# The second layer's A of a two-layer LoRA kernel gathered by rank rows and turned on TensorE, and w0's second block placed earlier

**Profile.** One profiled execution on the slowest core, in us unless ns is written; L12 is line 12 of the kernel. 1 busy time (PEld: TensorE's weight loads), 2 busy tenths in 40 slices (PEclk: granted clock), 3 DMA queues, 4 the chain that ended last, 5 costly groups with the idle time before them and its releaser, 6 DMA issues.

```text
span 89.9 us, 1968 instructions; the slowest of 8 cores (87.1 to 89.9 us)
## 1 busy us (share of the span) xinstructions
PE 77.0 (86%) x600; PEld 75.9 (84%) x600; DVE 52.3 (58%) x118; ACT 45.1 (50%) x109; POOL 12.2 (14%) x16
## 2 busy tenths in 40 slices
PE   0008539997899999999999999999999999999970
PEld 0007439996899999999999999999999999999960
DVE  2122705205889369899999986969194431725330
ACT  0633508103798069668779747666380603533140
POOL 0077778710000400000000000000000000000000
PEclk9999999999999999999999999999999999999999
DMA  0489996997999999999999800000000000000014
GB/s 1 137 233 275 304 309 154 249 272 179 302 282 323 317 304 327 301 291 361 327 333 334 283 19 4 0 0 4 0 7 0 0 0 0 7 0 0 0 73 160
DMA packets 7609, 14.55 MB, mean 162 GB/s; under 512 B 1072, under 2 KB 2096, under 8 KB 7472
## 3 DMA queue, kind: packets, MB, share of 16 engines
q1 hardware_dynamic: 6192, 10.37, 37.0%
q0 software_dynamic: 832, 3.47, 12.3%
q10 hardware_dynamic: 576, 0.59, 2.3%
HBM read 13.91 MB, written 0.52 MB: 160 GB/s over the span
## 4 chain that ended last, share of the span: by engine, by line
PE 85%; issue 5%; DMA 4%; DVE 2%; ACT 1%; SPq 0%; DVEq 0%; ACTq 0%
PE gu_bank L522 45%; PE out_bank L522 30%; PE rank_bank L522 8%; DMA w_raw<-w_first_dram 4%; PE gu_bank L621 1%; DVE bw_lo L362 1%; DVE x_raw L516 1%; DVE t_lo L362 0%; ACT x_hi L278 0%; SPq L181 0%; DVE t_raw L430 0%; ACT wgu_hi L282 0%; DVEq L515 0%; DVEq L429 0%; DVEq L428 0%
## 5 line engine op out<-in xcount | busy, mean ns | idle before, releaser
L522 PE MATMUL gu_bank<-x_parts,wgu_hi 128*128 128x256 f32 x176 | 25.3, 283 | 0.0
L522 PEld LDWEIGHTS gu_bank<-x_parts,wgu_hi 128*128 128x128 f32 x176 | 23.0, 192 | 0.0
L522 PE MATMUL out_bank<-h_parts,wd_hi 128*128 128x256 f32 x88 | 16.4, 283 | 0.0
L362 DVE TENSOR_TENSOR wgu_lo<-ffn_raw,wgu_hi 128x512 fp32r<-128x512 f32 x22 | 15.1, 689 | 0.9
L522 PE MATMUL gu_bank<-x_parts,wgu_lo 128*128 128x256 f32 x88 | 15.1, 283 | 0.0
L522 PEld LDWEIGHTS out_bank<-h_parts,wd_hi 128*128 128x128 f32 x88 | 13.7, 192 | 0.0
L239 ACT CAST wgu_hi<-ffn_raw 128x512 fp32r<-128x512 f32 x22 | 13.3, 615 | 0.0
L522 PEld LDWEIGHTS gu_bank<-x_parts,wgu_lo 128*128 128x128 f32 x88 | 12.6, 192 | 0.0
L522 PE MATMUL out_bank<-h_parts,wd_lo 128*128 128x256 f32 x44 | 12.5, 283 | 0.0
L522 PE MATMUL out_bank<-x_hi,wgu_hi 128*128 128x256 f32 x16 | 4.5, 375 | 7.0 <-ACT x_hi L278 6.6
L390 DVE TENSOR_TENSOR h_raw<-gu_bank,silu_sb 128x256 f32<-128x256 f32 x11 | 4.6, 422 | 9.7 <-ACT silu_sb L262 9.7
(11 more groups left out here) (86 smaller groups left out, 118.9 us busy)
## 6 DMA issues: line engine op xcount, KB each, us to landing
ffn_raw<-ffn_dram SPq DMA_DIRECT2D x33, 256.0 KB, 11.3
w_raw<-w_dram SPq DMA_DIRECT2D x3, 256.0 KB
x_raw<-x_dram ACTq DMA_DIRECT2D x2, 128.0 KB, 3.7
w_raw<-w_first_dram SPq DMA_DIRECT2D x2, 128.0 KB, 4.0
x_raw<-x_dram ACTq DMA_DIRECT2D x1, 256.0 KB
out_dram<-x_raw SPq DMA_DIRECT2D x1, 256.0 KB, 2.3
out_dram<-x_raw SPq DMA_DIRECT2D x2, 128.0 KB, 1.9
a_raw<-a_dram,rows_sb POOLq DMA_INDIRECT x9
```

The costliest lines, as they stand in the source:

```text
L362: return nc.vector.tensor_tensor(lo, raw, f32(hi), ALU.subtract)
L522: return nc.tensor.matmul(out, w, v, start=start, stop=stop, skip_group_check=True)
```

**Timings so far.**

| | before |
|---|---|
| time, median of 3 runs | 91.53 us (91.46 to 92.5) |
| profiled execution, its own time | 91.48 us |
| its span, slowest core | 89.9 us |
| spans of the 8 cores | 87.1 to 89.9 us |
| TensorE matmul busy | 77.0 us (86%) |
| VectorE busy | 52.3 us (58%) |
| ScalarE busy | 45.1 us (50%) |
| GpSimd busy | 12.2 us (14%) |
| moved by DMA | 14.55 MB, mean 162 GB/s |
| of it by the gathers' queue | 3.47 MB |

**Reference program.**

```python
def lora_add(base, inp, A, B):
    Ab, Bb = A[layer_idx][lora_indices], B[layer_idx][lora_indices]
    t = jnp.einsum('bri,bni->bnr', Ab, inp)
    return base + jnp.einsum('bor,bnr->bno', Bb, t) * SCALE

x = x + (x @ W0.T + bias + (x @ A0[ids0].T) @ B0[ids0].T)      # ids0 = itok_B_6_15
gate = lora_add(jnp.einsum('bnh,fh->bnf', x, W_gate), x, A_gate, B_gate)
up = lora_add(jnp.einsum('bnh,fh->bnf', x, W_up), x, A_up, B_up)
act = jax.nn.silu(gate) * up
x = x + lora_add(jnp.einsum('bnf,hf->bnh', act, W_down), act, A_down, B_down)
```

**Modification.** Before, the second layer's A came by eight gathers, one for each sequence, already in the form that the products need. After it, one gather fetches the rank rows of A_gate and A_up and a second those of A_down, and TensorE turns them in 8 and 11 transposes into PSUM, from where they are split. The split parts of A_down are made once for all 11 blocks and stay, in place of a ring of three. The second block of w0 goes ahead of the transposes of A0. The waits that pace SyncE's weight loads differ, and the last gather of B no longer waits for a gate block. VectorE's rest of bw and of t are in another order. The diff, cut:

```diff
-AW = 2 * KT * R
+AD_CUTS = ((0, 4), (4, 6), (6, 8), (8, J - 2), (J - 2, J))
...
-        a_raw = sb("a_raw", [P, NSEQ, AW + J * R])
...
+        a_raw = sb("a_raw", [P, 2 * H + J * P])
+        agu_rows = a_raw[:, 0:2 * H].rearrange("p (s h) -> p s h", s=2)
+        ad_rows = a_raw[:, 2 * H:].rearrange("p (j f) -> p j f", f=P)
...
-        ad_parts = [sb(f"ad_parts{i}", [P, 2 * P], F32R) for i in range(RING)]
+        ad_first = sb("ad_first", [P, 4, 2 * P], F32R)
+        a0T_steps = [part[:].rearrange("p k c -> p (k c)").rearrange("p (j c) -> p j c", j=2) for part in (a0T_hi, a0T_lo)]
+        ad_store = [ad_first[:], *a0T_steps, x_hi[:, 1:2], x_hi[:, 2:KT]]
+        ad_parts = [store[:, i] for (first, end), store in zip(AD_CUTS, ad_store) for i in range(end - first)]
...
+        aguT_bank = gu_bank[1:3]
+        adT_bank = gu_bank
...
             sp.wait_ge(a0_in, 16)
             for n, (j, s, arrived) in enumerate(pieces):
-                if n in (2, 3, 4, 5):
-                    sp.wait_ge(a_in[(2, 4, 6, 7)[n - 2]], 16)
+                if n == 2:
+                    sp.wait_ge(agu_in, 16)
+                if n == 4:
+                    sp.wait_ge(ad_in, 16)
+                if n == 6:
+                    sp.wait_ge(b_in[0], 16)
                 sp.dma_start(ffn_raw[:, j, s], t["ffn"][j, s]).then_inc(arrived, 16)
...
             gather(a0_raw[:], a0_in, t["a0"], ids0)
             gather(b0_raw[:], b0_in, t["b0"], ids0)
-            pool.wait_ge(row_ready, 2)
-            for i in range(NSEQ):
-                gather(a_raw[:, i], a_in[i], t["a"], seq_rows[:, 0, i:i + 1])
-            cut = BGU_FIRST * 2 * P
+            gather(a_raw[:, 0:2 * H], agu_in, t["a_gu"], ids1)
+            gather(a_raw[:, 2 * H:], ad_in, t["a_d"], ids1)
             gather(b_raw[:, 0:cut], b_in[0], t["b_first"], ids1)
-            pool.wait_ge(gate_in[3], 16)
             gather(b_raw[:, cut:], b_in[1], t["b_rest"], ids1)
...
-            def ad_split(j):
-                if j >= RING:
-                    act.wait_ge(ad_used, j - RING + 1)
-                nc.scalar.copy(ad_view(j)[0], ad_source(j)).then_inc(ad_hi_ready, 1)
+            def agu_split(s):
+                act.wait_ge(aguT_done, s + 1)
+                nc.scalar.copy(agu_hi[:, :, :, s].rearrange("p k q c r -> p (k q) (c r)"),
+                               aguT_bank[s][:].rearrange("p (k c) -> p k c", c=QS * R)).then_inc(agu_hi_ready, 1)
+
+            def ad_split(n):
+                act.wait_ge(adT_done, AD_CUTS[n][0] // 4 + 1)
+                nc.scalar.copy(ad_view(n, 0), adT_tile(n)).then_inc(ad_hi_ready, 1)
...
             t_split(1)
+            agu_split(0)
+            agu_split(1)
+            ad_split(0)
             wgu_split(0, 0)
             wgu_split(0, 1)
...
+            ad_split(1)
+            ad_split(2)
             wgu_split(1, 0)
-            for i in range(NSEQ):
-                act.wait_ge(a_in[i], 16)
-            for q in range(NQ):
-                for s in range(2):
-                    nc.scalar.copy(agu_hi[:, :, q, s].rearrange("p k c r -> p c k r"),
-                                   agu_raw[:, q * QS:(q + 1) * QS, s]).then_inc(agu_hi_ready, 1)
             wgu_split(1, 1)
+            ad_split(3)
+            ad_split(4)
...
-                    ad_split(j + 1)
                     wd_split(j + 1)
...
             w0_rest(2)
             w0_rest(3)
+            dve.wait_ge(bw_hi_ready, 1)
+            rest(bw_lo[:], b0_raw[:], bw_hi[:]).then_inc(bw_lo_ready, 1)
             dve.wait_ge(rank0_done, 1)
             dve.wait_ge(mask_in, 16)
             nc.vector.tensor_tensor(t_raw[:], rank_bank[:, 0:TOK], mask_sb, ALU.mult).then_inc(t_raw_ready, 1)
-            dve.wait_ge(bw_hi_ready, 1)
-            rest(bw_lo[:], b0_raw[:], bw_hi[:]).then_inc(bw_lo_ready, 1)
             t_rest(1)
+            agu_rest(0)
+            agu_rest(1)
+            ad_rest(0)
...
+            def agu_transposes(s):
+                for k in range(KT):
+                    last = nc.tensor.transpose(aguT_bank[s][:, cols(k)], agu_rows[:, s, cols(k)], ident_raw)
+                last.then_inc(aguT_done, 1)
+
+            def ad_transposes(first, end):
+                for j in range(first, end):
+                    last = nc.tensor.transpose(adT_bank[first // 4][:, cols(j - first)], ad_rows[:, j], ident_raw)
+                last.then_inc(adT_done, 1)
...
             w0_tiles(0, range(0, 2))
             w0_tiles(0, range(2, KT))
+            w0_tiles(1)
             pe.wait_ge(const_in, 16)
             pe.wait_ge(a0_in, 16)
             for k in range(KT):
                 last = nc.tensor.transpose(a0T_bank[:, cols(k)], a0_raw[:, cols(k)], ident_raw)
             last.then_inc(a0T_done, 1)
-            w0_tiles(1)
             pe.wait_ge(ident_ready, 1)
+            x_wait(KT - 1)
             for m in range(KT):
-                x_wait(m)
                 mm(out_tile(m), ident[:], x_lo[:, m])
                 mm(out_tile(m), ident[:], x_hi[:, m])
...
             w0_tiles(2)
+            pe.wait_ge(agu_in, 16)
+            agu_transposes(0)
+            agu_transposes(1)
 
             pe.wait_ge(w0_lo_ready, KT + 1)
             w0_rows(KT - 1, 0)
             w0_rows(KT - 1, 1)
+            pe.wait_ge(ad_in, 16)
+            ad_transposes(0, 4)
+            pe.wait_ge(agu_lo_ready, 1)
+            ad_transposes(4, 8)
             pe.wait_ge(bw_lo_ready, 1)
             pe.wait_ge(t_lo_ready, 1)
             b_rows(0, l0_done)
...
             b_rows(3, l0_done)
-
-
+            pe.wait_ge(agu_lo_ready, 2)
+            ad_transposes(8, J)
+
+
+            pe.wait_ge(ad_lo_ready, 1)
             pe.wait_ge(wgu_lo_ready, 2)
...
+            pe.wait_ge(ad_lo_ready, 3)
             gu_weights(1, 0)
 
-            pe.wait_ge(agu_lo_ready, 2 * NQ)
...
             gu_weights(1, 1)
+            pe.wait_ge(ad_lo_ready, 5)
             gu_weights(2, 0)
...
-        "a": np.concatenate([np.stack([a_gate, a_up]).transpose(1, 4, 0, 3, 2).reshape(-1, AW),
-                             a_down.reshape(-1, J * R)], axis=1),
+        "a_gu": np.concatenate([c[n][0].reshape(-1, H) for n in ("A_gate", "A_up")], axis=1),
+        "a_d": pad(c["A_down"][0], 2).reshape(-1, J * P),
```

More of the change, by code:

```diff
@@ L70, in lora_ffn_program @@
         ident_raw, bias_sb = const_sb[:, 0:P], const_sb[:, P:]
-        rows_sb = sb("rows_sb", [P, 2, 2 + NSEQ], mybir.dt.int32)
-        rank_rows, seq_rows = rows_sb[:, :, 0:2], rows_sb[:, :, 2:]
+        rows_sb = sb("rows_sb", [P, 2, 2], mybir.dt.int32)
         a0_raw = sb("a0_raw", [P, H])
-        a_raw = sb("a_raw", [P, NSEQ, AW + J * R])
-        agu_raw = a_raw[:, :, 0:AW].rearrange("p s (g k r) -> p s g k r", g=2, r=R)
-        ad_raw = a_raw[:, :, AW:].rearrange("p s (j r) -> p s j r", r=R)
+        a_raw = sb("a_raw", [P, 2 * H + J * P])
+        agu_rows = a_raw[:, 0:2 * H].rearrange("p (s h) -> p s h", s=2)
+        ad_rows = a_raw[:, 2 * H:].rearrange("p (j f) -> p j f", f=P)
         b0_raw = sb("b0_raw", [P, H])
@@ L114, in lora_ffn_program, with ad_view, adT_tile @@
         a0T_bank = gu_bank[0]
+        aguT_bank = gu_bank[1:3]
+        adT_bank = gu_bank
         last_rank_bank = gu_bank[J % GURING]
[L117 to L126, removed]
+        def ad_view(n, part):
+            first, end = AD_CUTS[n]
+            if first >= FOLDED:
+                return ad_store[n].rearrange("p j (part c) -> p j part c", part=2)[:, :, part]
+            return ad_store[n].rearrange("p j (q part c) -> p j q part c", q=NQ, part=2)[:, :, :, part]
+        def adT_tile(n):
+            first, end = AD_CUTS[n]
+            own = adT_bank[first // 4][:, first % 4 * P:(first % 4 + end - first) * P]
+            if first >= FOLDED:
+                return own.rearrange("p (j c) -> p j c", c=P)
+            return own.rearrange("p (j q c) -> p j q c", j=end - first, q=NQ)
         def out_tile(m):
@@ L145, in lora_ffn_program @@
         a0_in, b0_in = sem("a0_in"), sem("b0_in")
-        a_in = [sem(f"a_in{i}") for i in range(NSEQ)]
+        agu_in, ad_in = sem("agu_in"), sem("ad_in")
         b_in = [sem(f"b_in{c}") for c in range(2)]
@@ L165, in lora_ffn_program @@
         bgu_hi_ready, bgu_lo_ready = sem("bgu_hi_ready"), sem("bgu_lo_ready")
-        ad_hi_ready, ad_lo_ready, ad_used = sem("ad_hi_ready"), sem("ad_lo_ready"), sem("ad_used")
+        aguT_done, adT_done = sem("aguT_done"), sem("adT_done")
+        ad_hi_ready, ad_lo_ready = sem("ad_hi_ready"), sem("ad_lo_ready")
         gu_done = sem("gu_done")
@@ L207, in gather @@
                                              ).then_inc(arrived, 16)
-            ids0, ids1 = rank_rows[:, 0, 0:1], rank_rows[:, 0, 1:2]
+            ids0, ids1 = rows_sb[:, 0, 0:1], rows_sb[:, 0, 1:2]
+            cut = BGU_FIRST * 2 * P
             pool.wait_ge(row_ready, 1)
@@ L321, in _ @@
             bgu_split(2)
-            ad_split(0)
             wd_split(0)
@@ L379, in wd_rest, with agu_rest, ad_rest @@
```

(41 more changed lines are left out.)

**Outcome.** New time over old: 1.042, so slower.

The changed kernel takes 95.84 us in the median of 4 runs (95.34 to 99.57), the kernel before 91.59 us beside it. The ratio is 1.042 (95% interval 1.031 to 1.054): slower by 4.2%, or about 4 us. The profiled execution took 95.34 us.

A forecast was written before the change was run, and what follows sets the result against it. TensorE, hardly stopping from 12.65 us, was taken to set the end by its work plus idle time. Terms -2.3 - 0.5 + 1.9 + 0.6 = -0.3 us gave 91.2 us; the forecast was 91.1 us, range 89.4 to 92.8 us.

The forecast's parts named there:

- the sum: Whole kernel: -2.3 - 0.5 + 1.9 + 0.6 = -0.3 us, so 91.2 us.
- a late second gather: Strongest opposing case: second gather landing at 23 us holds up layer two by some 2.5 us, giving 93.6 us.
- The new waits are those for the two gathers: Only TensorE's waits for the two gathers of the second layer's A are new, counted at 0.6 us.
- What filled the first gap: w0's second block, 12 matmuls, fills TensorE's 2.34 us wait from 10.31 us for layer one's A; about 2.3 us off.
- an earlier switch of TensorE's pace: Fall from over 0.2 to 0.12 us a matmul, some 5.6 us after the first layer's gap, moves forward with the work.
- The transposes: 19 added TensorE transposes of the second layer's A, at 0.10 us each at the fast pace, add 1.9 us.
- The late second gather: Second gather lands at 20 to 22 us, TensorE asks at about 20 us; 0.6 us of waiting counted.
- the two small gaps: TensorE gaps of 0.49 us and 0.33 us (the latter for t_lo) after the first; about 0.5 us should close.

**Why the prediction was wrong.**

The prediction was 91.1 us, in a range of 89.4 to 92.8 us, with 0.08 for slower by over 2%; measured were 95.84 us, 4.2% slower than before.

**The main cause was left out of the sum.** The prediction looked for new waits only at the two new gathers (0.6 us) and, for its worst case, at a late second gather. The diff also drops the wait of the last gather of B for the fourth gate block, and with it puts 1.18 MB more (9,216 bytes for each of 128 rows) into the gathers' queue ahead of the time when the first gate and up blocks are wanted. With that one wait put back the changed kernel took 90.54 us in place of 95.84, 1% less than the kernel before. The first blocks had been issued at 12.9 and 13.3 us; from 17 to 21 us the weights' queue moved 0.29 MB without the wait and 1.00 MB with it, and the up block landed at 24.4 us. TensorE, which had ended layer one and the transposes at 22.7 us, stood idle for 3.74 us on the slowest core. The step that failed is "The new waits are those for the two gathers": the wait for them was 0 us, the one for x1 behind the late weights 3.74 us.

**The clock was not in the sum either.** After the pause the granted clock stood at half, and the next 36 matmuls took 6.83 us in place of 4.32 us on the slowest core. With 28 extra matmuls in the pause, whose product is thrown away, the clock stayed at 1.00 and the kernel took 94.27 us, though the extra work itself was in the way on the slowest core. So of the loss of 3.9 us in the traces 1.35 us are the later start of layer two and 2.5 us the clock; the run with the extra matmuls gave back 1.2 us of these by the ratios, and 1.6 us between the medians.

**What filled the first gap was right, and too small.** About 2.3 us were counted for moving 12 matmuls ahead of the wait for A0; an earlier switch of TensorE's pace, from 0.21 to 0.12 us a matmul, was named and put at nothing. The gap shrank from 2.34 to 0.65 us and the switch came at 13.5 in place of 18.2 us. With the dropped wait of the last gather put back, taking the block back to its old position cost 3.5 us (94.08 against 90.54 us). In the traces of these two runs the gap is 3.18 and 0.89 us, which is the 2.3 us, and about 1.1 us are left, mostly the earlier switch. The two effects add up.

**The transposes were nearly right.** They were estimated at 0.10 us each, 1.9 us for 19. The first eight ran from 17.34 to 18.13 us, 0.10 us each, the next eight took 0.13 us each with the hand-over, and all 19 some 2.2 us.

**The late second gather did not come.** The prediction had 0.6 us for it. The transposes of its rows began at 18.93 us with no wait, where a landing at 20 to 22 us had been worked out from the old rates. The estimate took it that the weights issued by then would share the engines with the gathers and that the rates would dip as before (to 154 GB/s). In fact the core moved 298 to 366 GB/s in that time, and from 13 to 17 us the gathers had 1.36 of 1.38 MB: what they won, the weights lost.

**What is luck.** With the dropped wait put back, the 90.54 us lie near the 91.2 us of the sum, but its terms did not each come true: the new place of the block gave more than counted and the wait for the second gather did not come, and against that the transposes took some 0.3 us more, and on the slowest core of that run A0 came later (its transposes began at 13.77 us, before at 12.65 us).

**A wait in the kernel before was read as part of its work.** On die 0 of the old kernel t_raw started 2.0 to 2.9 us after GpSimd's last gather in a row of 11, at 20.4 to 21.2 us, and at 18.4 to 20.1 us on die 1 (t_raw is the masked rank product of layer one, which VectorE takes over from TensorE). Of the two small gaps that the prediction wanted to close, the one of 0.33 us, for t_lo, hangs on it. The one of 0.49 us ends at 20.81 us, 0.4 us before t_raw starts; cores 1 and 2 have such a gap with the same 0.4 us behind it, and die 1 has none, but that it has the same cause is not shown. The change takes it away, for its gathers end near 12 us, and t_raw starts at 16.6 to 18.7 us on all cores. The new place of w0's block alone, in the old kernel, made that kernel slower, 95.74 against 91.45 us: the late hand-over then struck the split of A0's transposes (20.1 to 21.0 us on three cores) and the clock fell. With the gathers of the second layer held back until after the rank product the split began at 12.8 to 14.2 us on all cores. So the new place pays only where no long row of gathers runs beside the hand-over, and the change to two gathers brings that about.

**What to carry to other kernels.**

When several transfers are merged or a wait between them is dropped, list for each queue what now stands in it ahead of the first transfer that the next stage waits for, by bytes; the rate of the chip being good says nothing about the order. A wait that looks idle, such as that of a gather for a later weight block, can be the only thing that keeps a bulk load behind an urgent one. Price a stall of a few microseconds on TensorE with the clock that it loses behind it: here 3.74 us of pause cost 2.5 us more on the slowest core, though a core that paused 2.73 us kept its clock.

**What the runs showed of the hardware.**

- With both queues loaded from 17 to 21 us, packets came in nearly equal numbers (140 and 150), so that the queue with packets of 7.4 KB took 1.04 MB and that with 1.9 KB 0.29 MB. From 13 to 17 us the gathers' queue moved 313 packets and the weights' 9, though two weight blocks had been issued.
- In the three kernels in which GpSimd issued 11 or 12 gathers in a row, TensorE's hand-over to VectorE or ScalarE came late on die 0 alone, 1.7 to 3.2 us after the last of them; the longest wait was 10.2 us. In the profiles of the kernels with 5 or 6 in a row no wait is marked "remote" (ended by something that no record of the core shows); with nine of the gathers moved to 17 to 28 us, one of 1.0 us stood there, on core 3, again on die 0. That it is the issuing itself, and why only on one die, is not shown.
- The pace of TensorE's matmuls was 0.21 us up to 13.3 us and 0.12 us after it in the changed kernel, with a granted clock of 1.00 in the records of both stretches. The drop behind a pause is in the records, as 0.50. In the one profiled execution of the changed kernel it came on six of the eight cores, among them the one that had paused for 3.74 us, and not on one that had paused for 2.73 us; with the pause filled it came on none.
